# Two attention layers and an MLP: softmax turned around, with exponentials out of PSUM behind the transposes, maxima subtracted by GpSimd, and sums by TensorE

## The edit

The kernel is rewritten around the same arithmetic. In both layers and all 32 banks: VectorE masks and takes the minimum as before, GpSimd subtracts it, TensorE transposes the shifted scores (not probabilities), and ScalarE takes the exponential while it moves the transposed bank from PSUM to SBUF. The sums over keys come from TensorE products of those exponentials with a constant of ones, already in the layout of the attention output; ScalarE or VectorE copies them to SBUF, and GpSimd inverts them by raising to the power -1. The wide inverses, their transposes, the accumulated sums, VectorE's totals and all `stay_awake` fillers are gone.

Around it: the keys of layer 0 come first and the queries second (`C0` to `C3` hold ctx, x and key weights), the query weights are two units of their own, values are computed in halves; 20 of the 31 units of weights are rounded by ScalarE and the other 11 by GpSimd, which rounded all of them before, and GpSimd makes the rests of four units. Layer 1's query product gives rows (moving 512) which are biased and transposed; keys and values of layer 1 are both products with weights standing, and the values are transposed back. There are five landing buffers instead of four, the eight buffers of scores and the eight of turned probabilities are given out bank by bank instead of by the parity of the batch, there are more rooms for MLP weights, and a different order on all engines. Bias rows come already spread over partitions from DRAM. The last output is in two parts of 256 columns, stored apart.

```diff
-SHIFTED = [(4, 1), (4, 3), (5, 1), (5, 3), (6, 1), (6, 3), (7, 1), (7, 3)]
+SHIFTED = [(0, 0), (0, 1), (0, 2), (0, 3), (1, 0), (1, 1), (1, 2), (1, 3), (2, 0), (2, 1), (2, 2), (2, 3), (3, 0), (3, 1), (3, 2), (3, 3), (4, 0), (4, 1), (4, 2), (4, 3), (5, 0), (5, 1), (5, 2), (5, 3), (6, 0), (6, 1), (6, 2), (6, 3), (7, 0), (7, 1), (7, 2), (7, 3)]
+SUMMED_BY_PE = [0, 1, 2, 3, 4, 5, 6, 7]
+EXPED_TURNED = [0, 1, 2, 3, 4, 5, 6, 7]
...
             @block.gpsimd
...
+                def invert(n):
+                    old = before(INV_OF, n)
+                    if old is not None:
+                        wait_drained(pool, ("AV", old))
+                    wait_drained(pool, ("D", n))
+                    count("inverted", n)
+                    pool.tensor_tensor(inv[INV_OF[n]][:, :], wide[WIDE_OF[n]][:, :], minus_one[:, :].broadcast_to([P, RC * R]),
+                                       ALU.pow).then_inc(inverted, 1)
...
                 def shift(n, j):
...
+                    keys = (2 * R, R)[layer(n)]
+                    blocks = 512 // keys
+                    part = pr[:, PR_OF[(n, j)], :].rearrange("p (h k) -> p h k", k=keys)
+                    least = nmax[:, n, blocks * j:blocks * (j + 1)].unsqueeze(2).broadcast_to([P, blocks, keys])
+                    count("shifted", (n, j))
+                    pool.tensor_tensor(part, part, least, ALU.subtract).then_inc(shifted, 1)
...
+                shift(3, 1)
+                shift(3, 2)
+                shift(3, 3)
+                shift(3, 0)
+                invert(1)
+                invert(2)
+                attended_lo(1)
+                invert(0)
+                invert(3)
...
+                shift(7, 2)
+                invert(5)
+                shift(7, 0)
+                shift(7, 3)
+                invert(6)
+                invert(7)
+                root(1, 0)
...
             @block.scalar
...
+                def weights_hi(u):
+                    wait_landed(act, u)
+                    wait_room(act, u)
+                    count("act_rounded", ("w", u))
+                    act.activation(room(u)[0], raw_of(u), ACT.Copy, scale=unit_scale(u)).then_inc(act_rounded, 1)
...
+                def exp_turned(n, j):
+                    old = before(PT_OF, (n, j))
+                    if old is not None:
+                        wait_attended(act, old[0])
+                    wait_full(act, ("P", n, j))
+                    act.activation(pT[:, PT_OF[(n, j)], :], bank(("P", n, j))[:, :], ACT.Exp, scale=-1.0).then_inc(emptied(("P", n, j)), 1)
...
+                def denominators(n):
+                    old = before(WIDE_OF, n)
+                    if old is not None:
+                        wait_wide_free(act, old)
+                    wait_full(act, ("D", n))
+                    act.activation(wide[WIDE_OF[n]][:, :], bank(("D", n))[:, 0:RC * R], ACT.Copy).then_inc(emptied(("D", n)), 1)
...
             @block.tensor
...
                 def probs(n, j):
...
-                    pe.wait_ge(exped, SB * n + j + 1)
+                    if n in EXPED_TURNED:
+                        pe.wait_ge(columns_loaded, 16)
+                        pe.wait_ge(shifted, place("shifted", (n, j)))
...
-                        mm = nc.tensor.transpose(bank(("P", n, j))[:, i * P:(i + 1) * P], pr[n % 2][:, j, i * P:(i + 1) * P], ident)
+                        mm = pe.transpose(bank(("P", n, j))[:, i * P:(i + 1) * P], pr[:, PR_OF[(n, j)], i * P:(i + 1) * P], ident)
...
+                def denominators(n):
+                    pe.wait_ge(zeroed, 10)
+                    wait_free(("D", n))
+                    for j in range(SB):
+                        wait_drained(pe, ("P", n, j))
+                    for a in range(2):
+                        for j in range(SB):
+                            part = pT[:, PT_OF[(n, j)], :].rearrange("p (c a q) -> p a c q", a=2, q=R)[:, a]
+                            ones = ones0[:, :] if layer(n) == 0 else ones1[:, a, :]
+                            mm = pe.matmul(bank(("D", n))[32 * j:32 * (j + 1), 0:RC * R], ones, part, start=a == 0, stop=a == 1)
+                    mm.then_inc(filled(("D", n)), 1)
...
-                stay_awake(('Q1', 0), 2)
-                query1(0)
-                query1(1)
-                query1(2)
...
+                turn("yT", 0, y[:, 0, :], ("A", 0))
+                down(11, 1)
+                down(2, 1)
+                query1(0, 0)
+                query1(0, 1)
+                down(15, 1)
+                down(10, 1)
+                turn("qT", 0, q_rows[:, 0, :], ("Q1", 0))
+                residual_rows("OP1", 0)
+                down(4, 1)
+                down(5, 1)
+                scores(5)
+                turn("yT", 1, y[:, 1, :], ("A", 1))
+                query1(1, 0)
+                query1(1, 1)
                 scores(4)
...
+                probs(7, 2)
                 attend(6)
+                denominators(6)
                 probs(7, 0)
+                output("OP1", 0, 1, PASSES[:1])
                 probs(7, 3)
+                output("OP1", 0, 1, PASSES[1:])
+                denominators(7)
                 attend(7)
+                output("OP1", 1, 0)
+                output("OP1", 1, 1, PASSES[:1])
+                output("OP1", 1, 1, PASSES[1:])
```

More of the change, by code:

```diff
@@ L310, in rest_by_pool @@
[L310 to L324 removed]
+            return float(DH1) ** -0.5 if u in ("Qa", "Qb") else 1.0
@@ new lines, in _ @@
+                load("KV1")
+                load("U0")
+                load_row("b2", b2_row, b2_loaded)
+                load("D0")
+                load("U1")
+                load("D1")
+                load("U2")
+                load("D2")
+                load("U3")
+                load("D3")
+                load("U4")
+                load("D4")
+                load("U5")
+                load("D5")
+                load("U6")
+                load("D6")
+                load("U7")
@@ L568, in exp @@
+                        if n in SUMMED_BY_PE:
+                            last = act.activation(part, part, ACT.Exp, bias=least, scale=-1.0)
+                        else:
+                            last = act.activation(part, part, ACT.Exp, bias=least, scale=-1.0, accum_out=den[:, n, at:at + 1])
+                    count("exped", (n, j))
                     last.then_inc(exped, 1)
                 def exp_shifted(n, j):
-                    act.wait_ge(shifted, SHIFTED.index((n, j)) + 1)
@@ new lines, in key1_hi, with value1 @@
+                def key1_hi():
+                    wait_drained(act, ("K1",))
+                    for a in range(2):
+                        count("act_rounded", ("K1", a))
+                        act.activation(KT1[0][:, :, a, :], Kn.rearrange("p (e r) -> p e r", e=E), ACT.Copy,
+                                       scale=column(PARITY + a)).then_inc(act_rounded, 1)
+                def value1():
+                    act.wait_ge(columns_loaded, 16)
+                    wait_full(act, ("V1",))
+                    act.activation(Vn, bank(("V1",))[:, 0:N], ACT.Identity, bias=column(BV1)).then_inc(emptied(("V1",)), 1)
@@ L602, in gelu, with middle_hi @@
                         .then_inc(emptied(("up", f)), 1)
+                def middle_hi(f):
+                    old = before(GS_OF, f)
+                    if old is not None:
+                        for e in range(E):
+                            wait_step(act, ("down", old, e))
+                    wait_drained(act, ("up", f))
+                    count("act_rounded", ("g", f))
+                    act.activation(gs[GS_OF[f]][0], g[G_OF[f]], ACT.Copy).then_inc(act_rounded, 1)
                 def load_gelu():
@@ new lines, in key1, with key1_lo @@
+                def key1():
+                    dve.wait_ge(columns_loaded, 16)
+                    wait_full(dve, ("K1",))
+                    dve.tensor_scalar(Kn, bank(("K1",))[:, 0:N], column(BK1), None, ALU.add).then_inc(emptied(("K1",)), 1)
+                def key1_lo():
+                    for a in range(2):
+                        wait_rounded(dve, "K1", a)
+                        dve.scalar_tensor_tensor(KT1[1][:, :, a, :], Kn.rearrange("p (e r) -> p e r", e=E), column(PARITY + a),
+                                                 KT1[0][:, :, a, :].bitcast(F32), ALU.mult, ALU.subtract).then_inc(k1_split, 1)
@@ new lines, in value1_spread, with middle_hi @@
+                def value1_spread():
+                    dve.wait_ge(zeroed, 10)
+                    wait_full(dve, ("V1t",))
+                    for e in range(E):
+                        heads = bank(("V1t",))[:, e * KW1:(e + 1) * KW1].rearrange("p (m a d) -> p a m d", a=2, d=DH1)
+                        for a in range(2):
+                            last = dve.tensor_copy(V1[:, e, :, a, a * DH1:(a + 1) * DH1], heads[:, a])
+                    last.then_inc(emptied(("V1t",)), 1)
+                def middle_hi(f):
+                    old = before(GS_OF, f)
```

(239 more changed lines are left out.)

1793 lines of the change are left out of this document (873 added, 920 removed), and 66 rows, old and new, of tables (FILLS, FREED_BY, ORDER, PR_OF).

## What the kernel has to compute

```python
# layer 0: 16 heads of 32; latents = x, keys and values from [ctx, x]; mask hides ctx keys
q  = latents @ q_w + q_b                       # (b, 128, 16, 32)
kv = concat([ctx, latents], 1) @ kv_w + kv_b   # k, v interleaved, (b, 256, 16, 32) each
attn = softmax(where(full_mask, einsum('bkhd,bnhd->bhkn', q, k) / 32, -inf))
h   = einsum('bhkn,bnhd->bkhd', attn, v) @ out_w + out_b + latents
out = rmsnorm(h, postnorm_w)
x1  = gelu(out @ mlp_w1 + mlp_b1) @ mlp_w2 + mlp_b2 + latents      # 512 -> 2048 -> 512
# layer 1: 32 query heads of 16, 8 key/value heads, keys and values from ctx
q = x1 @ Wq + bq;  k = ctx @ Wk + bk;  v = ctx @ Wv + bv
attn = softmax(q k^T / 4 + add_mask)           # 32 heads, 128 x 128
y = (attn v) @ Wo + bo + x1
return layernorm(y) * gamma + beta
```

## The kernel as it stood

| | |
|---|---|
| time, median of 3 runs | 171.12 us (170.3 to 171.43) |
| span of the profiled execution, slowest core (3) | 165.9 us |
| spans of the 8 cores | 160.7 to 165.9 us |
| mean granted TensorE clock, core 3 | 0.978 |
| TensorE busy | 147.8 us, 89% |
| VectorE busy | 123.8 us, 75% |
| GpSimd busy | 72.2 us, 44% |
| ScalarE busy | 70.7 us, 43% |
| DMA | 19.75 MB, 119 GB/s mean |

### Its profile

How to read it: one execution, slowest core, us unless ns; L and a number is a source line. 1 busy time by engine, 2 the same in 40 slices (tenths; PEclk the granted TensorE clock), 3 DMA queues, 4 the chain that set the end, 5 groups by cost and what they waited for, 6 DMA issues and landing times. The chain is left out here.

```text
span 165.9 us, 3348 instructions; the slowest of 8 cores (160.7 to 165.9 us)
## 1 busy us (share of the span) xinstructions
PE 147.8 (89%) x1141; PEld 120.4 (73%) x1141; DVE 123.8 (75%) x349; ACT 70.7 (43%) x214; POOL 72.2 (44%) x82
## 2 busy tenths in 40 slices
PE   7899989589999999899999996998689979798970
PEld 5688867467888778899899975885469756575750
DVE  0569476599899747799798199569542899999983
ACT  3135141089599952323023201240022589799600
POOL 1243650697423646280450076056594224554311
PEclk9999999987999999999999999999689999999999
DMA  5988669993783120535558306713000000000002
GB/s 150 251 252 220 176 96 225 347 268 115 149 327 130 47 83 0 138 121 193 187 140 253 119 0 183 258 65 126 0 4 0 0 0 6 2 0 4 0 33 93
DMA packets 7199, 19.75 MB, mean 119 GB/s; under 512 B 784, under 2 KB 1552, under 8 KB 7184
## 3 DMA queue, kind: packets, MB, share of 16 engines
q1 hardware_dynamic: 7184, 19.55, 39.8%
HBM read 19.02 MB, written 0.52 MB: 118 GB/s over the span
## 5 line engine op out<-in xcount | busy, mean ns | idle before, releaser
L566 ACT ACTIVATE pr<-pr,nmax 128x256 f32<-128x256 f32 (+1 forms) x64 | 28.3, 447 | 11.4 <-DVE nmax L755 11.4
L755 DVE CUSTOM_DVE_ANT_0 pr<-bank,madd 128x128 f32<-128x128 f32 (+1 forms) x96 | 25.6, 329 | 1.3 <-PE bank L1136 0.7
L601 ACT ACTIVATE pr<-bank,columns_sb 128x256 f32<-128x256 f32 x16 | 7.6, 477 | 30.5 <-PE bank L321 29.5
L1136 PE MATMUL bank<-columns_sb,pr 128*128 128x128 f32 x128 | 17.0, 276 | 0.9 <-ACT pr L572 0.8
L1136 PEld LDWEIGHTS bank<-columns_sb,pr 128*128 128x128 f32 x128 | 14.2, 141 | 4.3 <-issue 1.4
L469 POOL TENSOR_TENSOR pr<-pr,nmax 128x512 f32<-128x512 f32 x8 | 8.3, 1040 | 14.5 <-DVE nmax L755 14.4
L873 DVE CAST KThi<-pr 128x256 fp32r<-128x256 f32 x16 | 7.1, 446 | 7.4 <-PE bank L321 7.4
L289 POOL TENSOR_SCALAR ring0hi<-raw 128x1024 fp32r<-128x1024 f32 (+1 forms) x6 | 6.4, 1069 | 13.4 <-DMA raw<-units 6.9
L566 ACT ACTIVATION_READ_ACCUMULATOR pr<-pr,nmax 128x1 f32 x64 | 12.2, 191 | 0.0
L289 POOL TENSOR_SCALAR ring1hi<-raw 128x1024 fp32r<-128x1024 f32 (+1 forms) x6 | 6.9, 1152 | 11.3 <-PE bank L321 7.8
L578 ACT ACTIVATE pT<-bank 128x512 f32<-128x512 f32 x19 | 10.9, 595 | 1.5 <-PE bank L1136 1.3
(11 more groups left out here) (216 smaller groups left out, 458.7 us busy)
## 6 DMA issues: line engine op xcount, KB each, us to landing
raw<-units SPq DMA_DIRECT2D x24, 512.0 KB, 4.2
raw<-pieces SPq DMA_DIRECT2D x8, 384.0 KB, 5.2
x_rows_sb<-x_rows SPq DMA_DIRECT2D x1, 512.0 KB, 12.8
bo_all<-rows SPq DMA_DIRECT2D x2, 256.0 KB, 8.9
raw<-units SPq DMA_DIRECT2D x2, 256.0 KB, 9.8
out<-nrm SPq DMA_DIRECT2D x2, 256.0 KB, 2.0
bv_all<-rows SPq DMA_DIRECT2D x1, 256.0 KB, 10.3
w_all<-rows SPq DMA_DIRECT2D x1, 256.0 KB, 10.6
```

Source lines behind the costliest of these rows:

```text
L566: last = nc.scalar.activation(part, part, ACT.Exp, bias=nmax[t][:, j * blocks + i:j * blocks + i + 1], scale=-1.0, accum_out=den[t][:, at: ...
L601: nc.scalar.activation(g[f % GS], bank(("up", f))[:, 0:N], ACT.Gelu_apprx_tanh, bias=column(B1 + f))\
L755: last = nc.vector.tensor_tensor_reduce(pr[t][:, j, cols], bank(("S", n, j))[:, cols], madd[:, e, :], -scale, FAR, ALU.add, ALU.min, nmax[ ...
L1136: mm = nc.tensor.transpose(bank(("P", n, j))[:, i * P:(i + 1) * P], pr[n % 2][:, j, i * P:(i + 1) * P], ident)
```

## Measured

Run time went up by 189.0%.

| | before | after |
|---|---|---|
| time, median | 170.95 us (170.3 to 171.43) | 493.94 us (493.57 to 494.15) |
| ratio | | 2.890, 95% interval 2.880 to 2.900 |
| profiled execution, time and span of the slowest core | span 165.9 us | 494.15 us, span 492.4 us |
| TensorE busy | 147.8 us, 89% | 164.1 us, 33% |
| GpSimd busy | 72.2 us, 44% | 402.3 us, 82% |

The account below looks back on a forecast made before the run. TensorE, busy 147.8 of 165.9 us, was taken as the bound; net -2.8 us of work left 145.0 us of products, with 13 to 14 us of waits a span about 158.5, time 163.5 us, range 154 to 176.

Parts of the forecast that it names:

- strongest way to the slower side: GpSimd's power on 256 elements per partition, estimated 4 us each, adds 14 to 15 us, ending at 178; slower chance 0.26.
- the rival's own price: Slow power on GpSimd: time ends at 178 us; chance of slower by over 1% 0.26.
- TensorE would cover part of four inverses in a row: Behind layer 0's subtractions, four inverses take 16 us ahead of the attention output; TensorE covers some 6.
- The gain from the rest of the rewrite: Whole kernel without a slow power: span about 158.5 us, 7.4 less; time about 163.5 us.
- TensorE's work: Products on TensorE: fillers and old transposes go, new transposes and sums come, net -2.8 us, leaving 145.0 us.
- The sums: 64 added TensorE products, shaped like the second layer's attention products, 0.067 us each, 4.3 us.
- TensorE's waits: TensorE's non-work of 24.4 us falls to 13 to 14, most at the start and in last output and normalization.
- The 17 filler products: Filler work on TensorE that goes, 6.3 us.
- three engines less crowded: On a bank's road from mask to transposed probabilities: one subtraction, four transposes, one exponential, with three engines less crowded.

## Afterwards

### Why the prediction was wrong

The main cause is the price of one operation: GpSimd's power of 256 elements per partition took 41.2 us, eight times, one after the other and in series with the attention products. With only that operation turned into a multiplication the kernel fell from 493.94 to 175.25 us. With only half of its columns turned, it took 336.15. With the power alone put into the kernel before, that one rose from 171.41 to 499.27. The eight powers were busy 330.3 us and the eight multiplications 5.9; of these 324.4 us between them 318.7 us, all but some 6, came out in the time.

**The prediction named this as its strongest way to the slower side, and mis-sized it tenfold.** It had one row, 0.559 us for a power of one element per partition against 0.190 us for a plain operation, and put 4 us on 256 elements, which gave 178 us. No row supported the 4. The difference, 0.369 us, could be fixed or could be paid for each element, and 256 elements could so cost anything from 0.6 to 0.369 x 256 = 94 us. What was measured is 0.16 us per element and about 0.4 us fixed. With a range that wide the bound belonged in the sum: at 94 us each, all eight in a row, the case was a kernel several times slower, not 14 us slower. The chances followed the invented middle, and the top of the range, 176 us, was below even the rival's own price.

**That TensorE would cover part of four inverses in a row was right in kind and of no weight.** At 41 us each it covered almost nothing: TensorE was busy 13.6 us of the 167 us in which the four of layer 0 ran.

**The gain from the rest of the rewrite was not there.** 163.5 us was forecast, and with the power turned into a multiplication the kernel took 175.25 against 171.41 before; the median span of its cores was 171.15 against 164.1. The span of core 3 was 173.6 us where 158.5 was forecast. Two terms of that sum were off.

- TensorE's work was forecast at 145.0 us and was 151.9. The sums were priced at 4.3/64 = 0.067 us a product. But the row's x64 counts each float32 product of that shape twice (four batches of eight are 32 products), so a product costs 0.134 us, and the 64 new ones cost 9.2 us and not 4.3. They are listed as x128 after. That is 4.9 of the 6.9 us; another 0.9 are the second layer's attention products (5.2 us against 4.3). With half of these products left out, the median span of the cores with a granted clock above 0.9 fell by 3.2 us, of which about 1 us was there before the first of them.
- TensorE's waits were forecast at 13 to 14 us and were 173.6 - 151.9 = 21.7 us. The 17 filler products, 6.3 us, did go, but their place was taken by waits, and 5.3 us of them stand at one place, the normalization behind layer 0 (below). The prediction called three engines less crowded; VectorE and ScalarE were (109.6 and 68.4 us busy against 123.8 and 70.7), and GpSimd was not.

GpSimd in the kernel with the multiplication, by timeline:

```profile
28.72 2.41 POOL L540 TENSOR_TENSOR ring2lo<-raw,ring2hi 128x1024 fp32r<-128x1024 f32 x1 [10.15 <-ACT ring2hi L705]
31.09 1.04 POOL L629 TENSOR_TENSOR pr<-pr,nmax 128x512 f32<-128x512 f32 x1
32.10 2.39 POOL L540 TENSOR_TENSOR ring4lo<-raw,ring4hi 128x1024 fp32r<-128x1024 f32 x1
34.45 1.29 POOL L562 TENSOR_TENSOR resid<-x_rows_sb,bo_row 128x512 f32<-128x512 f32 x1
35.70 5.01 POOL L629 TENSOR_TENSOR pr<-pr,nmax 128x512 f32<-128x512 f32 x4
40.68 1.28 POOL L568 TENSOR_TENSOR x_rows_sb<-x_rows_sb,b_row 128x512 f32<-128x512 f32 x1
41.92 4.39 POOL L629 TENSOR_TENSOR pr<-pr,nmax 128x512 f32<-128x512 f32 x3
46.27 1.27 POOL L562 TENSOR_TENSOR resid<-x_rows_sb,bo_row 128x512 f32<-128x512 f32 x1
47.69 1.28 POOL L568 TENSOR_TENSOR x_rows_sb<-x_rows_sb,b_row 128x512 f32<-128x512 f32 x1
48.93 10.04 POOL L629 TENSOR_TENSOR pr<-pr,nmax 128x512 f32<-128x512 f32 x8
58.94 2.16 POOL L593 TENSOR_TENSOR inv<-wide,minus_one 128x256 f32<-128x256 f32 x2
```

From 28.7 to 61.1 us it stands still for under 0.2 us in all. Sixteen subtractions, two rests of weights and four residual additions are one queue that every bank of layer 0 passes through. Busy time by stretch there:

```profile
30.00:76.00 46.00, 39.46 (x429) 30.10 (x427) 37.93 (x94) 24.85 (x40) 41.27 (x34) 1.00 0.39 119
```

TensorE idles 6.5 us of it. The MLP's first `up` product started at 75.5 us as the median of eight cores, and at 67.6 us in the kernel before, 7.9 us later; the end came 7 us later as the median span of all cores, 171.15 against 164.1. So the two kernels part before the MLP begins. GpSimd's queue is a part of it that was tested: with half of layer 0's subtractions left out the MLP began 3.3 us earlier and the cores with a clock above 0.9 ended 2.4 us earlier, 0.7 us of both being there before the first subtraction.

The traces show a further part that the prediction did not look at: which products cover the normalization behind layer 0. On core 3 the MLP began 6.5 us later (76.5 against 70.0 us). TensorE's products before it took 2.3 us more (66.3 against 64.0), its waits 4.2 us more (10.2 against 6.1), and the waits differ at the normalization. First the kernel with the multiplication, then the kernel before:

```profile
PE bank L1497 <- DVE nrm L1064: 2.5, 2, 2.2
PE bank L1486 <- DVE aThi L1053: 1.2, 1, 1.2
L1527 PE MATMUL bank<-QThi,ring3hi 128*128 128x256 f32 x8 | 2.9, 366 | 1.6 <-DVE QTlo L1070 1.6
76.00:119.00 43.00, 41.38 (x258) 37.64 (x258) 20.42 (x30) 14.27 (x29) 8.19 (x7) 0.93 0.30 99
```

```profile
PE bank L1222 <- DVE nrm L826: 0.7, 1, 0.7
69.00:117.00 48.00, 45.01 (x290) 39.66 (x289) 39.16 (x54) 10.57 (x21) 19.06 (x15) 1.00 0.45 143
```

The kernel before puts layer 1's key and value products into this wait (64.6 to 70.0 us), so that TensorE waits 0.7 us; the rewrite does them from 39.2 us on, in the middle of layer 0, and waits 2.5 + 1.2 + 1.6 = 5.3 us. TensorE was then busy 5.2 of the 10 us from 66 to 76, and its granted clock fell to 0.50 for 76 to 80 us and was 0.70 up to 84, where the kernel before had 1.00; that is some 3.2 us of full clock, an estimate ((1 - 0.50) x 4 + (1 - 0.70) x 4). What putting these products back would gain was not run, and the parts overlap, so that they can't be added up: how the loss divides between the waits at the normalization, GpSimd's queue, TensorE's added sums and the order of the lists stays open.

**The totals by engine hid this.** GpSimd is busy only 77.8 of 173.6 us in that kernel, 45%, hardly more than the 44% of before, since ScalarE now rounds 20 of the 31 units of weights. Its work had moved into one stretch that every bank of layer 0 waits for.

Putting a reciprocal on VectorE in the power's place does not save the rewrite. It took 182.86 us with 1.745 us for each of eight, 14.0 us of VectorE's time. The Trainium skill, VectorE: DVE Perf Modes, section First, the fixed hardware budget, says that a reciprocal runs as an iterated divide with a repeat count of 8 where an addition needs one slice of the pipe; the trace agrees in kind, with 1.745 us for the reciprocal of 256 columns beside 0.425 us for a multiplication of the same size. The kernel before has the queries on the partitions, inverts 8 or 16 sums in each and spreads the result:

```profile
L767 DVE RECIPROCAL rec<-den x8: 186/225/254, 42.2 to 155.5; 128x8 f32<-128x8 f32 x4, 128x16 f32<-128x16 f32 x4
```

In the rewrite the sums leave TensorE with the queries along the columns, each sum repeated in 32 partitions in layer 0 and in 16 in layer 1, so every partition has 256 to invert, 32 or 16 times as many. That layout makes any operation with a price per element dear here.

### What to carry to other kernels

An operation seen only on one element per partition has no known price on a tile: bound it both ways, by all of the excess being fixed and by all of it being paid per element, and if the upper bound dwarfs the rest of the sum, it belongs in the range and the chances. Count the elements per partition of such an operation in the layout in which it runs: the same sums were 8 or 16 per partition before and 256 after. When work moves to an engine with a low busy share, add it up in the stretch where the others wait for it. When independent products move to another place, ask which wait they covered. And check a row's count against the program before dividing by it.

### What the runs showed of the hardware

- A power on GpSimd costs about 0.16 us per element of a partition: 0.559 us for 1, 20.74 for 128, 41.16 for 256. A multiplication with the same operands took 0.61 us for 256, and a reciprocal of 256 on VectorE 1.745 us. The Trainium skill, GPSIMD Engine Reference, in its opening, calls the Vector engine roughly twice as fast for ordinary elementwise arithmetic. For the inverse of 256 columns, a power on GpSimd against a reciprocal on VectorE, the runs show 41.16 against 1.745 us, a factor of 24, and the measurement decides.
- TensorE's granted clock fell to 0.53 in the stretch from 58 to 225 us of the kernel after, near the lower of its two levels, 1.2 GHz, when the engine had little to do, and was 0.97 before it and 0.93 in the MLP behind it. The Trainium skill, TensorE: Matmul & The Clock Gate, section What's actually happening, says that the throttled state is the default and activity releases it; the trace agrees. It cost little here: TensorE's busy time was 164.1 us against 151.9 with the multiplication, 12 of the 319 us between the two kernels at the most.
- A float32 product with 32 columns of weights appears in the groups as two instructions (the sums: x128 for 64 products, x64 when half of them were left out), while a transpose of 128 columns appears as one (x128 for 128).
- TensorE's granted clock fell behind a short stretch of little work too: busy 5.2 of the 10 us from 66 to 76 in the kernel with the multiplication, then 0.50 from 76 to 80, 0.70 from 80 to 84 and 1.00 from 84 on, while it was busy without a break from 80 us on.
